# Two blocks of the shared expert moved from ahead of the routed loop to behind it

## The chip, the cores and the metric

The kernel runs on one core of a Trainium2 chip. The metric is the time of one execution on the device, in microseconds (us); the profiler also records one execution with every instruction of the core's engines: TensorE (PE for matmuls, PEld for weight loads), VectorE (DVE), ScalarE (ACT), GpSimd (POOL) and SyncE (SP), and the DMA queues.

## What is computed

The input is 16 batches of 256 rows of 128 numbers (4096 tokens). Four layers follow each other, each with a layer norm ahead and a residual sum: a linear attention, a mixture of experts, a softmax attention with 16 heads, and the same mixture of experts once more. The mixture of experts, cut to what matters:

```python
router_probs = softmax(x @ gate_w + gate_b)
expert_values, expert_indices = top_k(router_probs, k=2)
h = gelu(x @ ew1[e] + eb1[e]);  y = h @ ew2[e] + eb2[e]      # for the two experts of each row
moe_out = sum over the two of weight * y
return x + gelu(x @ sh_w1 + sh_b1) @ sh_w2 + sh_b2 + moe_out   # the shared expert takes every row
```

The inner width is 512, and there are 8 experts.

## The kernel before, in words

Each engine has an instruction list written out by hand, in `build`; waits on counters (semaphores) tie the lists together, and nothing reorders them. The change touches the first pass through the mixture of experts, `moe_blocks(0)` on each engine, and in it the place of the shared expert's work.

The **shared expert** is computed in 16 blocks of 256 rows. Block n is four steps: `up_shared(n)` on PE (12 matmuls that the profile lists under L932 with `xT,w1s`), a gelu on ACT (L1553), `down_shared(n)` on PE (16 matmuls in 32 bit, L1091, and two for the bias, L1094), and `result_shared(n)` on DVE, which adds the result to `xres` (L2090).

The **routed experts** are computed in 39 blocks of 256 sorted rows. To know which rows belong to a block, the kernel inverts the list of places: for eight groups of tiles DVE makes one-hot tables (L2171, L2173), ACT multiplies one of them by the token numbers (`number` on ACT, L1598), and PE multiplies the two and sums over the groups in the bank `IDX` (`number` on PE, L932 with `oneblk,onerow`; a matmul with zeros closes the sum). DVE turns the sum into `tok_i` (L2189). From there POOL gathers the rows, two indirect DMAs for each block (`fetch_rows`, L768); PE transposes them (`turn`, L1116), ACT copies them to `xg` (L1579), PE runs `up_routed` (L932 with `xg,w1s`), ACT the gelu, DVE the split into two halves of 16 bit (L2157, L2159), PE `down_routed` (L1076), DVE writes the result to `yst` (L2219) and SP stores it to DRAM. PE transposes block n + 3 and runs the first half of block n + 2 while block n is finished, and POOL's buffers hold four blocks.

The constant `AHEAD[0]`, in the code `m.ahead`, says how many of the 16 shared blocks are computed **ahead of the routed loop**, in `inverse_beside_shared`, woven between the steps of the inversion. The others follow **behind the last routed blocks**; that stretch is called the ramp here. Two of its `up_shared` stand between the last three routed blocks. In the ramp POOL waits until every routed result is stored and then gathers the two results of each token (`fetch_y`, L782), batch by batch; DVE adds them to `xres` (`combine_gathered`, L2364). DVE does batch 0 between the shared results 12 and 13, and batch 1 behind shared result 14; then it goes on to the layer norm of the softmax attention for the first four tiles (L2325 to L2379), which PE's next transposes (`next_turns`, L1213) wait for. Batches 2 and 3 follow in the start of the attention.

In `inverse_beside_shared` on PE the first transpose, `turn(0, 0, 0)`, stands in front of the last `down_shared` of the blocks ahead. It waits for POOL's gather of block 0.

Of the kernel before, what the change touches and what calls it, by code (L numbers as in the profile page):

```python
# [34 lines left out]
def build(nc, x, W_q, W_k, W_v, qkv_w, qkv_b, out_w, out_b, gate_w, gate_b, sh_w1, sh_b1, sh_w2,  # L35
# [13 lines left out]
    REST = NBLK - 4 * LOOPED  # L49
    NT = NBLK * BT  # L50
    NS = T // BT
    AHEAD = (10, 10)
    RW = 2 * D + 2 * E
    ER = T * P + BR
    NO_ROW = 1 << 20
# [32 lines left out]
    with ctx:  # L88
# [265 lines left out]
        class Moe:  # L354
            def __init__(self, r):
                self.ahead = AHEAD[r]
                if r == 0:
                    self.logits = sem("m0_logits")
                    self.shifted = sem("m0_shifted")
                    self.exp = sem("m0_exp")  # L360
                    self.step = sem("m0_step")
                    self.mask = sem("m0_mask")
                    self.rank = sem("m0_rank")
                    self.onehot = sem("m0_onehot")
                    self.inblk = sem("m0_inblk")
                    self.numbered = sem("m0_numbered")
                    self.index = sem("m0_index")
                    self.tok = sem("m0_tok")
                    self.rows_out = sem("m0_rows_out")
                    self.rows = [sem(f"m0_rows{u}") for u in range(4)]  # L370
                    self.ygath = [sem(f"m0_ygath{u}") for u in range(4)]
                self.up = sem(f"m{r}_up")
                self.gelu = sem(f"m{r}_gelu")
                self.hi = sem(f"m{r}_hi")
                self.split = sem(f"m{r}_split")
                self.down = sem(f"m{r}_down")
                self.y = sem(f"m{r}_y")
                self.turn = sem(f"m{r}_turn")
                self.xg = sem(f"m{r}_xg")
                self.y_out = [sem(f"m{r}_y_out{u}") for u in range(4)]  # L380
                self.half = sem(f"m{r}_half")
                self.last = sem(f"m{r}_last")
# [157 lines left out]
        def turn_of(m, n):  # L540
            return n if n < m.ahead else NBLK + n
# [912 lines left out]
        def _(act):  # L1454
# [60 lines left out]
            def post_std(g):  # L1515
                act.wait_ge(Post.var, g + 1)
                gs = ds(GT * g, GT)
                act.activation(rstd[:, gs], var[:, gs], ACT.Sqrt, bias=epsx[:, 0:1], scale=1.0 / (D * XS * XS))\
                    .then_inc(Post.std, 1)

            def post_hi(g):
                act.wait_ge(Post.norm, g + 1)
                act.activation(group(hl, g)[:, :, 0:D], group(xn, g), ACT.Copy).then_inc(Post.hi, 1)

            def post_copy(o, b):
                act.activation(two(xT, b), o[:, 0:4 * P].rearrange("p (c f) -> p c f", c=CB), ACT.Copy)\
                    .then_inc(Post.xT, 1)
# [9 lines left out]
            def post_exp(p):  # L1537
                act.wait_ge(Post.shifted, p + 1)
                act.activation(part_of(prob, p), part_of(shifted, p), ACT.Exp, scale=1.0 / PS).then_inc(Post.exp, 1)

            def moe_blocks(r):
                m = moe[r]
                if r == 0:
                    act.wait_ge(m.shifted, 1)
                    act.activation(prob[:, :, :], prob[:, :, :], ACT.Exp, scale=1.0 / PS).then_inc(m.exp, 1)
                else:
                    post_std(NG - 1)

                def gelu(q, u, e):
                    act.wait_ge(m.up, q + 1)  # L1550
                    for c in range(CH):
                        f = slice(c * BR, (c + 1) * BR)
                        last = act.activation(h32[:, u % 2, f], HB[u % 2][:, f], ACT.Gelu_apprx_tanh,  # L1553
                                              bias=b1T[:, ds(e * CH + c, 1)], scale=1.0 / PS)
                    last.then_inc(m.gelu, 1)

                def gelu_shared(n):
                    q = turn_of(m, n)
                    if m.ahead <= n < m.ahead + 2:
                        act.wait_ge(m.split, NBLK - 1 + n - m.ahead)  # L1560
                    elif n >= 2:
                        act.wait_ge(m.down, q - 1)
                    gelu(q, q, E)

                def gelu_routed(n, u, e):
                    if isinstance(n, int) and n < 2:
                        act.wait_ge(m.down, m.ahead + n - 1)
                    else:
                        act.wait_ge(m.split, n - 1)
                    gelu(m.ahead + n, u, e)  # L1570

                def experts(n, k):
                    return nc.values_load_multi_w_load_instructions(
                        bexp_i[0:1, ds(n, k)], engines=[mybir.EngineType.Activation], min_val=0, max_val=E - 1,
                        skip_runtime_bounds_check_because="VectorE kept it within 0 and E - 1")[1]

                def copy_out(n, u):
                    act.wait_ge(m.turn, n + 1)
                    act.activation(xg[:, u, :], TB[u % 2][:, 0:2 * BR], ACT.Copy).then_inc(m.xg, 1)  # L1579


                act.activation(warm[:, :], eps[:, 0:1], ACT.Gelu_apprx_tanh)
                def last_group_beside_shared():
                    first = GB * (NG - 1)
                    post_hi(NG - 1)
                    gelu_shared(0)
                    for b in range(first, NBATCH):
                        act.wait_ge(Post.turned, b - first + 1)
                        post_copy(TB[b % 2], b)
                    for n in range(1, m.ahead):  # L1590
                        gelu_shared(n)
                        if n == 5:
                            post_exp(2)

                def number(g):
                    act.wait_ge(m.inblk, g + 1)
                    for c in range(4):
                        last = act.activation(oneblk[:, g % 2, c, :, :], oneblk[:, g % 2, c, :, :], ACT.Copy,  # L1598
                                              scale=ids_c[:, 4 * g + c:4 * g + c + 1])
                    last.then_inc(m.numbered, 1)  # L1600

                def inverse_beside_shared():
                    tables = {4: (0,), 5: (1, 2), 6: (3,), 7: (4, 5), 8: (6, 7)}
                    for n in range(m.ahead):
                        for g in tables.get(n, ()):
                            number(g)
                        gelu_shared(n)

                if r == 0:
                    inverse_beside_shared()  # L1610
                else:
                    last_group_beside_shared()
                copy_out(0, 0)
                copy_out(1, 1)
                es = experts(0, 2)
                gelu_routed(0, 0, es[0])
                copy_out(2, 2)
                gelu_routed(1, 1, es[1])
                with act.Fori(0, LOOPED) as i:
                    es = experts(4 * i + 2, 4)  # L1620
                    for u in range(4):
                        n = 4 * i + u
                        copy_out(n + 3, (u + 3) % 4)
                        gelu_routed(n + 2, u, es[u])
                gelu_routed(NBLK - 1, 2, experts(NBLK - 1, 1)[0])
                for n in range(m.ahead, NS):
                    gelu_shared(n)
# [139 lines left out]
            std(1)  # L1767
            norm(1)
            moe_blocks(0)
            next_first()  # L1770
            attention(attn_start, attn_body, attn_end)
            moe_blocks(1)


# [810 lines left out]
```

## Time and profile before

| what | value |
|---|---|
| median of three runs (lowest, highest) | 798.38 us (792.3, 799.54) |
| the profiled execution, its own time | 797.57 us |
| its span, from the first instruction to the last | 795.8 us |
| busy share of the span: PE, DVE, ACT, POOL | 83%, 79%, 67%, 61% |
| mean granted clock of TensorE | 0.931 of full speed |

The profiled execution lies 0.81 us below the median, and its span 1.77 us below its own time. All times of the trace count from the span's start. The first pass through the mixture of experts lies between about 102 us and 286 us: up to 134 us the routing and its inversion, up to 265 us the routed blocks, then the ramp. A busy share is an average over all stages, so a stage is read from its own instructions and waits.

### The profile page before, as it was taken

To read this page: it belongs to the slowest core of one execution; us is meant where nothing else is said; L and a number is where in the kernel's file an instruction comes from. 1 tells how busy PE (TensorE), PEld (TensorE's weight loads), DVE (VectorE), ACT (ScalarE), POOL (GpSimd) and SP (SyncE) were. 2 spreads that over 40 slices of the span, in tenths; PEclk is the share of its full clock that TensorE was granted. 3 is DMA by queue.
4 is the path that set the end of the run, shared out by engine and by line. 5 is a ranking of instruction groups with operands and counts; after the bars stand their busy time and mean duration, and the time that the engine had idled before them with its cause. 6 is when DMAs were issued, how large, how long until landed. Compare 5 with 4: busy or idle time off the path is not lost.

```text
span 795.8 us, 22802 instructions
## 1 busy us (share of the span) xinstructions
PE 662.3 (83%) x7807; PEld 477.1 (60%) x7808; DVE 625.8 (79%) x1404; ACT 534.4 (67%) x1288; POOL 482.6 (61%) x504
## 2 busy tenths in 40 slices
PE   0655599899999958988898989899979899999991
PEld 0433488798998932333343444443448779898891
DVE  7799886777777368999998999889855367787838
ACT  4865867666766453887886889878864566666640
POOL 4998602788884378676087736027877637777730
PEclk9999599999999975999997999989988989999996
DMA  6231300233325111010000100000112322222236
GB/s 209 60 100 33 106 2 11 69 84 89 87 84 73 46 44 37 5 33 23 2 2 27 29 2 2 2 2 23 51 54 83 91 64 76 89 81 87 70 113 211
DMA packets 52521, 46.88 MB, mean 59 GB/s; under 512 B 8787, under 2 KB 44795, under 8 KB 52456
## 3 DMA queue, kind: packets, MB, share of 16 engines
q1 hardware_dynamic: 43368, 28.02, 12.1%
q0 software_dynamic: 9088, 17.98, 8.2%
q8 instruction: 42, 0.69, 0.4%
q14 instruction: 23, 0.19, 0.1%
HBM read 26.76 MB, written 20.13 MB: 59 GB/s over the span
## 4 chain that ended last, share of the span: by engine, by line
PE 32%; DVE 25%; POOL 20%; issue 9%; ACT 8%; DMA 3%; SPq 1%; DVEq 0%; ACTq 0%; POOLq 0%
PE ps L932 17%; POOL scratch L768 11%; DVE mx L2411 10%; PE ps L1076 7%; POOL rows L870 7%; PE ps L1333 3%; DVE xres L2285 2%; PE ps L1091 2%; ACT xn L1466 2%; DVE hlo L2404 1%; PE ps L1116 1%; DVE hhi L2398 1%; ACT scratch L1684 1%; DVE stats L1786 1%; PE ps L1346 1%
## 5 line engine op out<-in xcount | busy, mean ns | idle before, releaser
L1553 ACT ACTIVATE h<-ps,b1T 128x256 f32<-128x256 f32 x440 | 171.7, 478 | 50.0 <-PE ps L932 46.4
L2411 DVE TENSOR_REDUCE mx<-ps 128x2 f32<-128x512 f32 x256 | 171.2, 683 | 18.2 <-PE ps L932 17.2
L1684 ACT ACTIVATE scratch<-ps 128x512 f32<-128x512 f32 x256 | 152.8, 615 | 38.8 <-PE ps L932 37.4
L768 POOL DMA_INDIRECT scratch<-rows,tok_i x78 | 92.3, 1184 | 58.8 <-DVE tok_i L2189 35.3
L932 PE MATMUL ps<-xg,w1s 128*128 128x256 f16 x936 | 117.1, 276 | 12.1 <-issue 9.6
L1076 PE MATMUL ps<-w2s,hhi 128*128 x1248 | 117.3, 219 | 0.0
L881 POOL DMA_INDIRECT ytok<-yst,didx x78 | 89.1, 1142 | 43.8 <-DVE yst L2219 22.7
L932 PE MATMUL ps<-kst,qst 32*128 32x256 f16 x512 | 98.6, 288 | 18.3 <-DVE mx L2411 15.5
L932 PEld LDWEIGHTS ps<-xg,w1s 128*128 x936 | 88.0, 99 | 26.2 <-issue 16.1
L1579 ACT ACTIVATE xg<-ps 128x512 f16<-128x512 f16 x78 | 46.6, 597 | 80.2 <-PE ps L1116 80.1
L2159 DVE SCALAR_TENSOR_TENSOR hlo<-h,hhi 128x1024 f16<-128x1024 f32 x78 | 95.6, 1225 | 2.7
L932 PE MATMUL ps<-hlo,kst 32*128 32x256 f16 x512 | 95.2, 282 | 1.9 <-ACT scratch L1684 1.8
L1076 PEld LDWEIGHTS ps<-w2s,hhi 128*128 128x128 f16 x1248 | 86.3, 98 | 0.1
L782 POOL DMA_INDIRECT gy<-ysorted,slot_i x64 | 62.8, 981 | 38.0 <-DMA ysorted<-yst 18.5
L1076 PE MATMUL ps<-w2s,hlo 128*128 x624 | 85.8, 219 | 0.0
L1333 PE MATMUL ps<-scratch,vx 128*32 128x256 f32 x1024 | 84.4, 403 | 1.3 <-ACT h L1689 0.7
L870 POOL DMA_INDIRECT rows<-hl,slot_i x64 | 63.2, 988 | 19.8 <-issue 18.5
L932 PEld LDWEIGHTS ps<-kst,qst 32*128 32x128 f16 x512 | 29.6, 93 | 75.4 <-DVE mx L2411 47.5
L2157 DVE TENSOR_SCALAR hhi<-h 128x1024 f16<-128x1024 f32 x78 | 54.3, 696 | 16.1 <-ACT h L1553 12.9
L1091 PE MATMUL ps<-w2f,h 128*128 128x128 f32 x512 | 65.1, 282 | 0.6 <-ACT h L1553 0.4
L2219 DVE SCALAR_TENSOR_TENSOR yst<-ps,b2s 128x256 f32<-128x256 f32 x78 | 33.1, 425 | 40.1 <-PE ps L1076 40.0
L1091 PEld LDWEIGHTS ps<-w2f,h 128*128 128x128 f32 x512 | 61.3, 196 | 1.3 <-ACT h L1553 0.7
(318 smaller groups left out, 1366.0 us busy)
## 6 DMA issues: line engine op xcount, KB each, us to landing
gy<-rows SPq DMA_DIRECT2D x39, 136.0 KB, 2.2
ysorted<-yst SPq DMA_DIRECT2D x39, 128.0 KB
h<-in_L_ffn_ew SPq DMA_DIRECT2D x16, 256.0 KB, 3.0
scratch<-ytok SPq DMA_DIRECT2D x16, 256.0 KB, 3.1
xres<-in_L_attn_a_x SPq DMA_DIRECT2D x4, 512.0 KB, 5.4
rows<-hl SPq DMA_DIRECT2D x4, 512.0 KB, 3.1
out_x<-xres SPq DMA_DIRECT2D x3, 512.0 KB, 4.3
scratch<-rows,tok_i POOLq DMA_INDIRECT x78
```

The costliest lines, as they stand in the source:

```text
L768: pool.indirect_dma_start(grow[:, BT * (f % 4) + t, :], None, rows_dram, bass.IndirectOffsetOnAxis(ap=tok_i[:, n:n + 1], axis=0))\
L782: pool.indirect_dma_start(gy[:, f % 4, TOPK * c + k, :], None, y_dram, bass.IndirectOffsetOnAxis(ap=slot_i[:, k, t:t + 1], axis=0))\
L870: pool.indirect_dma_start(region_dram, bass.IndirectOffsetOnAxis(ap=slot_i[:, k, t:t + 1], axis=0), hl[:, t, :], None).then_inc(moe[0].row ...
L881: pool.indirect_dma_start(ytok_dram, bass.IndirectOffsetOnAxis(ap=didx[:, u, t:t + 1], axis=0), yst[:, u, t, :], None, bounds_check=most, ...
L932: return pe.matmul(o, a, b, start=start, stop=stop)
L1076: last = pe.matmul(YB[u % 2][:, t, :], h[:, u % 2, at:at + P], w, start=(c, k, t) == (0, 0, 0), stop=(c, k, t) == (CH - 1, 2, BT - 1), ski ...
L1091: pe.matmul(YB[q % 2][:, t, :], h32[:, q % 2, at:at + P], w2f[:, c * D:(c + 1) * D], start=(c, t) == (0, 0), stop=False, skip_group_check= ...
L1333: last = pe.matmul(ps[32 * hh:32 * hh + 32, 4, n * SEQ:(n + 1) * SEQ], vx[:, u, kc, 4 * (2 * jp + n) + hh, :], prb[:, (4 * g + hh) % 8, n ...
L1553: last = act.activation(h32[:, u % 2, f], HB[u % 2][:, f], ACT.Gelu_apprx_tanh, bias=b1T[:, ds(e * CH + c, 1)], scale=1.0 / PS)
L1684: act.activation(prb[:, (s // 4 * 4 + (s + 2) % 4) % 8, :], ps[:, s % 2, :], ACT.Exp, scale=HD ** -0.5 / (PS * PS))\
L2159: dve.scalar_tensor_tensor(hlo[:, u, :], h32[:, u, :], XS, hhi[:, u, :], ALU.mult, ALU.subtract)\
L2411: dve.tensor_reduce(mx[:, c, j:j + 5:4], ps[:, 2 + s % 2, :].rearrange("p (n k) -> p n k", n=2), AX_X, ALU.max).then_inc(Att.mx, 1)
```

## The change

`AHEAD[0]` becomes 8, so that shared blocks 0 to 7 are computed ahead of the routed loop and 8 to 15 behind it. The second pass keeps 10. ACT's table of which group is numbered beside which shared block named block 8, which is no longer there; groups 6 and 7 are now numbered behind the loop over the blocks, with the same instructions.

```diff
-    AHEAD = (10, 10)
+    AHEAD = (8, 10)
...
                 def inverse_beside_shared():
-                    tables = {4: (0,), 5: (1, 2), 6: (3,), 7: (4, 5), 8: (6, 7)}
+                    tables = {4: (0,), 5: (1, 2), 6: (3,), 7: (4, 5)}
                     for n in range(m.ahead):
                         for g in tables.get(n, ()):
                             number(g)
                         gelu_shared(n)
+                    for g in (6, 7):
+                        number(g)
```

No instruction is added or taken away; some change their place. PE's list at the end of the inversion, the difference between the kernel before (-) and after (+):

```order
 L1094 MATMUL ps<-bt,ones 128x128 x2
-L932 MATMUL ps<-oneblk,onerow 128x78 x8
-L932 MATMUL ps<-xT,w1s 128x256 x12
-L932 MATMUL ps<-oneblk,onerow 128x78 x8
+L932 MATMUL ps<-oneblk,onerow 128x78 x16
 L932 MATMUL ps<-zero 128x78
-L1091 MATMUL ps<-w2f,h 128x128 x8
-L1094 MATMUL ps<-bt,ones 128x128 x2
-L932 MATMUL ps<-xT,w1s 128x256 x12
-L1091 MATMUL ps<-w2f,h 128x128 x8
-L1094 MATMUL ps<-bt,ones 128x128 x2
 L1116 MATMUL ps<-ident,scratch 128x128 x4
```

One `up_shared` no longer stands between the last two groups, and two `down_shared` and one `up_shared` no longer stand between the closing of the sum and the first transpose of gathered rows (L1116), which now follows the closing directly, with `down_shared(7)` behind it. (L1091 counts 8 here where the trace counts 16, since a matmul in 32 bit leaves two records.)

PE's list behind the last routed block (L1076):

```order
 L1076 MATMUL ps<-w2s,hhi 128x128 x2
+L1091 MATMUL ps<-w2f,h 128x128 x8
+L1094 MATMUL ps<-bt,ones 128x128 x2
+L932 MATMUL ps<-xT,w1s 128x256 x12
+L1091 MATMUL ps<-w2f,h 128x128 x8
+L1094 MATMUL ps<-bt,ones 128x128 x2
+L932 MATMUL ps<-xT,w1s 128x256 x12
 L1091 MATMUL ps<-w2f,h 128x128 x8
```

Two pairs of `down_shared` and `up_shared` come in there, ahead of the six `down_shared` and four `up_shared` that stood there.

DVE's list in the ramp, before, from the last routed result on, and behind it the same place after:

```order
L2219 SCALAR_TENSOR_TENSOR yst<-ps,b2s 128x256
L2090 SCALAR_TENSOR_TENSOR xres<-ps,xres 128x256 [waits m0_down,ln_added] x3
L2364 SCALAR_TENSOR_TENSOR xres<-gy,wtop,xres 128x128 [waits m0_ygath0,m0_y]
...
L2090 SCALAR_TENSOR_TENSOR xres<-ps,xres 128x256 [waits m0_down,ln_added] x2
L2364 SCALAR_TENSOR_TENSOR xres<-gy,wtop,xres 128x128 [waits m0_ygath1]
```

After (its lines are numbered two higher):

```order
L2221 SCALAR_TENSOR_TENSOR yst<-ps,b2s 128x256
L2092 SCALAR_TENSOR_TENSOR xres<-ps,xres 128x256 [waits m0_down,ln_added] x5
L2366 SCALAR_TENSOR_TENSOR xres<-gy,wtop,xres 128x128 [waits m0_ygath0,m0_y]
...
L2092 SCALAR_TENSOR_TENSOR xres<-ps,xres 128x256 [waits m0_down,ln_added] x2
L2366 SCALAR_TENSOR_TENSOR xres<-gy,wtop,xres 128x128 [waits m0_ygath1]
```

Two more shared results stand ahead of the sum of batch 0, and with it ahead of all that follows on DVE.

## Rows read from the trace of the kernel before

**Rows 1.** Chain that ended last, 131 to 136 us: start, us, what.

```profile
131.37 0.14 issue
...
133.64 0.25 DVE tok_i L2189
134.17 1.20 POOL scratch L768
```

**Rows 2.** Timeline of PE, 131 to 147 us: start, us, operation, [idle before].

```profile
131.51 0.45 PE L932 MATMUL ps<-oneblk,onerow 128*128 128x78 f16 x8 [0.79 <-ACT oneblk L1598]
131.80 1.47 PE L932 MATMUL ps<-xT,w1s 128*128 128x256 f16 x12
133.11 0.46 PE L932 MATMUL ps<-oneblk,onerow 128*128 128x78 f16 x8
...
133.44 2.02 PE L1091 MATMUL ps<-w2f,h 128*128 128x128 f32 x16
...
138.62 0.39 PE L1116 MATMUL ps<-ident,scratch 128*128 128x128 f16 x4
138.84 2.00 PE L1091 MATMUL ps<-w2f,h 128*128 128x128 f32 x16
...
140.80 0.39 PE L1116 MATMUL ps<-ident,scratch 128*128 128x128 f16 x4
141.69 1.48 PE L932 MATMUL ps<-xg,w1s 128*128 128x256 f16 x12 [0.51 <-issue]
...
145.94 1.48 PE L932 MATMUL ps<-xg,w1s 128*128 128x256 f16 x12 [0.96 <-ACT xg L1579]
```

**Rows 3.** Timeline of POOL and PEld in the same stretch.

```profile
135.67 0.96 POOL L768 DMA_INDIRECT scratch<-rows,tok_i  x1 [0.30 <-issue]
...
140.72 0.96 POOL L768 DMA_INDIRECT scratch<-rows,tok_i  x1 [0.30 <-issue]
...
143.23 0.23 PEld L1116 LDWEIGHTS ps<-ident,scratch 128*128 128x128 f16 x4 [0.34 <-DMA scratch<-rows,tok_i]
```

**Rows 4.** Timeline of ACT and DVE in the same stretch.

```profile
129.99 2.63 ACT L1598 ACTIVATE oneblk<-oneblk,ids_c 128x156 f16<-128x156 f16 x8
...
145.05 0.91 DVE L2157 TENSOR_SCALAR hhi<-h 128x1024 f16<-128x1024 f32 x1 [1.05 <-ACT h L1553]
```

**Rows 5.** Timeline of PE at the last transpose of the routed blocks.

```profile
254.27 0.40 PE L1116 MATMUL ps<-ident,scratch 128*128 128x128 f16 x4 [0.55 <-DMA scratch<-rows,tok_i]
```

**Rows 6.** Granted clock by stretch: stretch, PE busy (count), ..., PEclk, DMA share, GB/s.

```profile
632.00:634.00 2.00, 0.90 (x10) 0.71 (x8) 0.42 (x1) 0.00 (x0) 0.39 (x1) 1.00 0.10 35
...
636.00:638.00 2.00, 1.18 (x9) 0.71 (x10) 0.17 (x1) 0.75 (x2) 0.00 (x0) 0.50 0.86 214
...
642.00:644.00 2.00, 1.89 (x17) 1.41 (x15) 1.45 (x2) 1.69 (x5) 0.00 (x0) 0.92 0.00 0
```

**Rows 7.** Timeline of PE at the start of the second pass's routed blocks.

```profile
636.61 1.17 PE L1116 MATMUL ps<-ident,gy 128*128 128x128 f16 x8 [3.71 <-DMA gy<-rows]
637.99 2.74 PE L932 MATMUL ps<-xg,w1s 128*128 128x256 f16 x12 [0.21 <-ACT xg L1579]
```

**Rows 8.** Timeline of PE in the ramp.

```profile
266.47 1.47 PE L932 MATMUL ps<-xT,w1s 128*128 128x256 f16 x12
...
269.68 1.47 PE L932 MATMUL ps<-xT,w1s 128*128 128x256 f16 x12
...
286.21 1.03 PE L1213 MATMUL ps<-ident,hl 128*128 128x128 f16 x8 [4.76 <-DVE hl L2379]
```

**Rows 9.** Timeline of DVE in the ramp.

```profile
276.37 0.42 DVE L2090 SCALAR_TENSOR_TENSOR xres<-ps,xres 128x256 f32<-128x256 f32 x1 [0.38 <-PE ps L1094]
279.58 0.42 DVE L2090 SCALAR_TENSOR_TENSOR xres<-ps,xres 128x256 f32<-128x256 f32 x1 [2.78 <-PE ps L1094]
280.09 1.27 DVE L2364 SCALAR_TENSOR_TENSOR xres<-gy,wtop,xres 128x128 f32<-128x128 f32 x4
```

**Rows 10.** Chain that ended last, the gather of batch 1's results.

```profile
277.26 2.80 DMA gy<-ysorted,slot_i
```

**Rows 11.** Waits of POOL in the attention, 297 to 545 us: us, times, longest.

```profile
POOL varx L795 <- DVE var L2346: 46.3, 3, 24.1
```

## The prediction

> **What bounds the kernel now.** I read the chain of waits first, then the timelines of the stretches that the change touches, engine by engine, then the granted clock. Three places count.
>
> The first is the end of the inversion. The chain runs from ACT's number tables over PE to `tok_i` and to POOL's first gather at 134.17 us [rows 1]. PE does not pace it: the sum of group 6 starts after 0.79 us of waiting for ACT [rows 2]. From there the gathers decide. POOL issues two for a block, and the second of block 2, issued at 140.72, has its rows used at 143.23, where PE had waited 0.34 us [rows 3]. So from the issue of a block's second gather to its first use it takes 2.51 us. For block 0 that gather is issued at 135.67, which makes its rows ready at 138.18, and PE's first transpose comes at 138.62. Thus the work of the shared expert between the closing of the sum and that transpose (`down_shared(7)`, `up_shared(9)`, `down_shared(8)`, from 133.44 to 138.6) fills a wait that would be there without it. The reader is to see that PE looks full here, and yet not it but POOL sets when the routed blocks begin.
>
> The second is the routed loop. At its end PE waits 0.55 us for the last gather [rows 5]; that is the room which PE has against POOL there, and no more.
>
> The third is the ramp. PE spends 3.21 us on each pair of `up_shared` and `down_shared` (269.68 less 266.47) [rows 8], and DVE follows it, waiting 2.78 us for PE ahead of shared result 14 at 279.58 [rows 9]. That result ends at 280.00. The rows of batch 1, which DVE takes next, are there at 280.06 (277.26 + 2.80) [rows 10], and DVE starts on them at 280.09 [rows 9]. So two chains, PE's shared blocks and POOL's gathers, end in the ramp within 0.1 us of each other, and everything behind, up to PE's `next_turns` at 286.21 after 4.76 us of idling [rows 8], hangs on DVE.
>
> **The change, part by part.**
>
> **Ahead of the gathers.** `up_shared(8)` no longer stands ahead of the sum of group 7. That sum started at 133.11 [rows 2]. Its table is ready at 132.62 (129.99 + 2.63) [rows 4], and from ACT's end to PE's start it takes 0.14 us [rows 1], so it can start at 132.76. `tok_i` and all gathers come 0.35 us earlier. The rest of what is taken away stood behind the closing of the sum and gives `tok_i` nothing.
>
> **The wait of PE.** PE now comes to `turn(0, 0, 0)` at about 133.3 us, and the rows of block 0 are ready at 138.18 - 0.35 = 137.83: PE idles for 4.5 us. Queued behind that wait on PE are `down_shared(7)`, `turn(1, 1, 0)` and `up_routed(0)`. On DVE shared result 7 waits for `down_shared(7)`, and behind it stand the weights and the first split, which had 1.05 us to spare [rows 4]; ACT waits for the transpose.
>
> At full clock PE would need 0.22 us for the transpose and 1.96 for `down_shared(7)` (138.84 to 140.80) [rows 2], and would be ready at 140.0 for block 1, whose rows come at about 140.4. It would enter the loop with the gathers, 0.35 us earlier than before. But the clock will not stay full. In the second pass PE idles 3.71 us ahead of the same transposes [rows 7]; then the granted clock is 0.50 (the lower level, 1.2 GHz) from the first matmul at 636.61 to 642.3 (0.92 in the stretch from 642 to 644) [rows 6], about 5.7 us, and the first 12 matmuls of `up_routed` take 2.74 us in place of 1.48 [rows 7, 2]. The idle time here is a little longer, so I take the same 5.7 us, to 143.5, and half the speed. The transpose then takes 0.44 us and `down_shared(7)` 3.92, to 142.2; the next transpose ends at 142.6; after 0.51 us for the registers [rows 2] `up_routed(0)` begins at 143.15, has 0.4 us of low clock and ends at 144.65; the third transpose and `up_routed(1)` end at 146.2, and with 0.5 us for registers `up_routed(2)`, the first in the loop, starts at 146.7. Before it started at 145.94, held by ACT's `xg` [rows 2]. PE enters the loop 0.75 us late, and 0.55 of that are taken up by its wait at the loop's end [rows 5]. The routed blocks end 0.2 us later than before. Both ends: 0.35 us earlier, if the clock stays or rises at once; and with the low clock through the whole entry `up_routed(0)` ends at 145.8, `up_routed(1)` at 148.8, and the loop begins at 149.3, 3.4 us late, or 2.85 at the end. I take +0.2, as the second pass is the nearest row.
>
> The Trainium skill's page "TensorE: Matmul & The Clock Gate", section "HAM oscillation — how this bites in real kernels", speaks against this change: a TensorE that idles through a wait for DMA is throttled, and the work behind the wait starts cold, at half speed; it advises an order of work that keeps the array warm over such waits. The trace agrees with the fall (0.50 after 3.71 us without a matmul) [rows 6, 7]. By that rule alone all of the work behind the wait up to the loop would be paid double, which is the upper end just given; a rise as early as the second pass shows it makes the +0.2.
>
> **The ramp.** Two pairs come in ahead of what was there: 2 x 3.21 = 6.42 us on PE. Nothing covers them: DVE takes its list in order, so batch 1 stands behind shared result 14, which now comes at 279.58 + 6.42 + 0.2 = 286.2. Batch 1 starts at 286.65 in place of 280.09, 6.56 us later, and with it the layer norm, `next_turns` and the attention. POOL is then early: it waits for DVE's variances. It already does so in the attention, 46.3 us in three waits [rows 11], and is not what paces it. So nothing gives the time back.
>
> **Sum**: 6.42 + 0.2 less 0.06 for the small wait on batch 1, some 6.6 us. Against the profiled execution's own time 797.57 + 6.6 = 804.2; the median is 0.81 above that execution, so I predict 805.0 us, 0.8% above 798.38.
>
> **Rivals.**
>
> **The cold start lasts** (slower by more). The place is the entry of the routed loop, the mechanism is the low clock, and it decides from the point where the clock is still low when `up_routed(1)` begins at about 145 us. For it: the idle time is 4.5 us against 3.71 in the second pass. Against: in the second pass PE's work behind the wait was enough to raise it in 5.7 us. It gives 6.42 + 2.85 - 0.06 = 9.2 us: 807.6. The Trainium skill's page named above states it as its rule for work behind a wait.
>
> **The inversion speeds up as much as the ramp slows** (not slower). If PE paced the tables, 6.42 us less of shared work ahead of the gathers would bring them forward by as much, and the change would be even: 798.4, or less if the ramp hides a part. For it: PE hardly idles there. Against: group 6 waits for ACT [rows 2], and of the work taken away only one `up_shared`, 1.31 us, stood ahead of `tok_i` at all. It decides where the sum of group 7 starts: at 132.8 it is refuted; it would have to come 3 us or more earlier.
>
> **The attention's start takes it back in part.** POOL now gathers batches 2 to 4 while DVE is still at the shared results. If POOL paced the start of the attention, one batch of four gathers, 4 x 1.26 = 5.0 us (140.72 less 135.67 for four gathers) [rows 3], would return: 800.0. Against: POOL's long waits for DVE [rows 11].
>
> **How the numbers follow.** Forecast 0.60, lasting cold start 0.20, even 0.10, given back in part 0.10. A difference of 1% (8.0 us, to 806.4) is about what a measurement of this kernel can tell from no change. The three runs before lie 7.2 us apart, so the forecast's 0.60, which stands 1.4 us below that bound, splits into 0.47 within and 0.13 above; the cold start's 0.20 into 0.17 above and 0.03 within; the partial return lies within; the even case splits into 0.07 within and 0.03 below. Faster 0.03, same 0.67, slower 0.30. The range goes from 799.5, just below the partial return, to 810, the cold start's 807.6 and some of the spread of the runs; it leaves out most of the even case.
>
> **What would show it.** In the trace after: `tok_i` at 133.3 and the first gather at 133.8; PE idle for about 4.5 us with the gather's DMA as the releaser, then granted clock 0.50 to about 143.5; the first `up_routed` of the loop at 146 to 147; eight `down_shared` in the ramp, 3.21 us apart; batch 1 on DVE near 286.6 with PE, not the DMA, as what it waited for last; `next_turns` near 292.8; and the same distances from there to the end. The prediction is wrong if the first gather comes more than a microsecond earlier, if the clock stays low into the loop, or if `next_turns` comes late and the end of the attention does not.

## The result, and the profile after

| | before | changed |
|---|---|---|
| median of ten runs each, taken together (lowest, highest) | 795.68 us (792.01, 799.54) | 804.71 us (799.89, 808.58) |
| the profiled execution, its own time | 797.57 us | 808.24 us |
| its span | 795.8 us | 806.5 us |
| mean granted clock of TensorE | 0.931 | 0.921 |

The ratio is 1.0116, interval 1.0083 to 1.0149: the change makes the kernel 9.2 us slower (0.0116 x 795.68), with an interval of 6.6 to 11.9 us. The time was forecast at 805.0 us, and the median is 804.71. But that agreement is luck, two errors which cancel: the three runs known before had a median of 798.38, more runs of the same kernel one of 795.68, and the rise was forecast at 6.6 us, the lower end of the interval.

The two profiled executions differ by more than the timed ones, 10.7 us. The first thing to find out is how much of that lies in the place of the change. In the trace after, the sum of group 6 already starts at 134.46 us; before it started at 131.51 [rows 2]. Of these 2.95 us, 2.94 are there already when DVE makes the masks of the routing (105.74 us before, 108.68 after), ahead of every instruction that changed its place, so they are scatter and no effect. I therefore read distances between landmarks that both traces have: **D1** from `tok_i` to the last write of `yst` (the routed blocks), **D2** from there to `next_turns` (the ramp), **T** their sum, and **E** from `next_turns` to the end of the span.

| distance, us | before | after | forecast change | change |
|---|---|---|---|---|
| D1, routed blocks | 131.19 | 131.40 | +0.55 | +0.21 |
| D2, ramp | 21.38 | 28.80 | +6.36 | +7.42 |
| E, attention and second pass | 509.59 | 510.07 | 0 | +0.48 |

D1 and E have their own scatter. Over the runs below, kernels with the same instructions in D1 have 129.99 to 131.89 us with eight blocks ahead (five traces) and 130.36 and 131.19 with ten (two), so a change of 0.21 or 0.55 us can't be read from D1. D2 repeats better: 28.80, 28.94 and 28.94 in the three traces with the changed kernel's ramp.

**Front.** The chain of waits after (start, us, what):

```profile
135.57 0.14 issue
135.71 0.50 PE ps L932 x9
136.21 0.02 issue
136.23 0.25 DVE tok_i L2191
136.48 0.28 issue
136.77 1.20 POOL scratch L768
```

From the start of group 6's sum to `tok_i` it takes 1.77 us (136.23 less 134.46); before it took 2.13 (133.64 less 131.51) [rows 1, 2]. So `tok_i` comes 0.36 us earlier, where 0.35 was forecast. PE's timeline in the same stretch and at the last transpose of the routed blocks:

```profile
134.46 0.45 PE L932 MATMUL ps<-oneblk,onerow 128*128 128x78 f16 x8 [0.79 <-ACT oneblk L1598]
135.71 0.45 PE L932 MATMUL ps<-oneblk,onerow 128*128 128x78 f16 x8 [0.80 <-ACT oneblk L1598]
136.00 0.20 PE L932 MATMUL ps<-zero 128*128 128x78 f16 x1
140.77 0.61 PE L1116 MATMUL ps<-ident,scratch 128*128 128x128 f16 x4 [4.57 <-DMA scratch<-rows,tok_i]
141.17 3.29 PE L1091 MATMUL ps<-w2f,h 128*128 128x128 f32 x16
...
144.63 1.47 PE L932 MATMUL ps<-xg,w1s 128*128 128x256 f16 x12
...
148.60 1.48 PE L932 MATMUL ps<-xg,w1s 128*128 128x256 f16 x12 [0.96 <-ACT xg L1579]
...
257.08 0.40 PE L1116 MATMUL ps<-ident,scratch 128*128 128x128 f16 x4 [0.47 <-DMA scratch<-rows,tok_i]
```

PE now waits 4.57 us for block 0's gather. The `down_shared(7)` behind it takes 3.29 us where 2.00 to 2.02 is usual [rows 2]: the clock. The granted clock by stretch (it is the number ahead of the last two):

```profile
136.00:138.00 2.00, 0.20 (x6) 0.06 (x2) 0.24 (x1) 0.00 (x0) 1.20 (x1) 0.76 0.00 0
...
140.00:142.00 2.00, 1.23 (x8) 1.23 (x9) 0.00 (x0) 0.58 (x1) 1.44 (x2) 0.50 0.19 55
142.00:144.00 2.00, 2.00 (x12) 2.00 (x12) 0.00 (x0) 0.01 (x1) 1.65 (x2) 0.54 0.22 66
144.00:146.00 2.00, 2.00 (x24) 1.85 (x23) 1.25 (x4) 0.60 (x1) 1.39 (x3) 1.00 0.11 33
```

It falls to 0.50 (the lower level, 1.2 GHz) and stays there to 143.85, worked out from the 0.54 of its stretch; that is 3.1 us after the first transpose. Yet the first `up_routed` of the loop starts 12.37 us after `tok_i` (148.60 less 136.23); before it was 12.30 (145.94 less 133.64) [rows 1, 2]. In this trace the slow entry is paid out of the time in which PE has no work left there. In the four other traces with the same front it takes 12.34, 12.35, 13.13 and 13.45 us, so the entry is late by between nothing and 1.15 us.

**Ramp.** DVE's timeline around batch 1:

```profile
288.80 0.42 DVE L2092 SCALAR_TENSOR_TENSOR xres<-ps,xres 128x256 f32<-128x256 f32 x1 [2.78 <-PE ps L1094]
289.14 1.31 DVE L2366 SCALAR_TENSOR_TENSOR xres<-gy,wtop,xres 128x128 f32<-128x128 f32 x4
...
291.39 0.17 DVE L2341 TENSOR_TENSOR mean<-stats 128x4 f32<-128x4 f32 x1
...
291.74 1.33 DVE L2345 TENSOR_SCALAR mean<-mean 128x4 f32<-128x4 f32 x1
291.82 1.26 DVE L2346 TENSOR_TENSOR gap<-gap 128x4 f32<-128x4 f32 x1
293.12 0.17 DVE L2348 SCALAR_TENSOR_TENSOR var<-gap,var 128x4 f32<-128x4 f32 x1
```

Shared result 14 waits for PE, and batch 1 directly behind it for nothing, as forecast. Result 14 starts 21.17 us after the last `yst` (267.63); before it was 14.75 (279.58 less 264.83) [rows 9]: +6.42, two pairs to the hundredth. Two rows are new. The small `mean` operation of DVE, whose neighbours of the same size take 0.17 us, takes 1.33 us, and the `gap` operation directly behind it, which overlaps it, 1.26 us. POOL at that time:

```profile
291.13 0.95 POOL L782 DMA_INDIRECT gy<-ysorted,slot_i  x1 [0.30 <-issue]
292.08 0.96 POOL L891 MEMSET hlo<- 128x1024 f16 x1
293.22 0.95 POOL L782 DMA_INDIRECT gy<-ysorted,slot_i  x1 [0.17 <-issue]
```

It clears the buffer `negmax` of the attention (`hlo` by the program's name), behind its 16 gathers for the ramp. That memset ends at 293.04, and DVE's two operations at 293.07 and 293.08. Before, the same operations took 0.17 and 0.15 us and were done by the time of the memset; rows of DVE, then of POOL, in the trace of before:

```profile
282.64 0.17 DVE L2343 TENSOR_SCALAR mean<-mean 128x4 f32<-128x4 f32 x1
282.72 0.15 DVE L2344 TENSOR_TENSOR gap<-gap 128x4 f32<-128x4 f32 x1
```

```profile
290.10 0.98 POOL L891 MEMSET hlo<- 128x1024 f16 x1
```

Counted from the last `yst`, DVE's `mean` operation stood at 17.81 us before and stands at 24.11 now (291.74 less 267.63); the memset stood at 25.27 before (290.10 less 264.83) and stands at 24.45, as the gathers start a little sooner. So the two, 7.5 us apart before, meet.

### The profile page after: what moved, and what is told of

It reads as the page before. It is cut to its first block, busy times and chain, and to the rows that moved or that the text cites. A ratio compares the mean times of both kernels' runs of the same rounds, so it can differ in the third digit from the quotient of the medians.

```text
span 806.5 us, 22802 instructions
## 1 busy us (share of the span) xinstructions
PE 666.9 (83%) x7807; PEld 480.2 (60%) x7808; DVE 627.2 (78%) x1404; ACT 534.5 (66%) x1288; POOL 483.0 (60%) x504
## 4 chain that ended last, share of the span: by engine, by line
PE 35%; DVE 24%; POOL 19%; ACT 9%; issue 9%; DMA 2%; SPq 1%; DVEq 0%; ACTq 0%; POOLq 0%
PE ps L932 17%; POOL scratch L768 11%; DVE mx L2413 9%; PE ps L1076 7%; POOL rows L870 7%; PE ps L1091 3%; PE ps L1333 3%; DVE xres L2287 2%; ACT xn L1466 2%; ACT scratch L1686 1%; DVE hlo L2406 1%; PE ps L1116 1%; DVE hhi L2400 1%; PE ps L1346 1%; DVE stats L1788 1%
## 5 line engine op out<-in xcount | busy, mean ns | idle before, releaser
L1553 ACT ACTIVATE h<-ps,b1T 128x256 f32<-128x256 f32 x440 | 171.8, 478 | 49.4 <-PE ps L932 45.7
L932 PE MATMUL ps<-xg,w1s 128*128 128x256 f16 x936 | 116.8, 275 | 11.9 <-issue 9.4
L1076 PE MATMUL ps<-w2s,hhi 128*128 x1248 | 117.2, 219 | 0.0
L1076 PEld LDWEIGHTS ps<-w2s,hhi 128*128 128x128 f16 x1248 | 86.3, 98 | 0.1
L1076 PE MATMUL ps<-w2s,hlo 128*128 x624 | 85.7, 219 | 0.0
L1091 PE MATMUL ps<-w2f,h 128*128 128x128 f32 x512 | 66.3, 285 | 0.4 <-ACT h L1553 0.2
L1091 PEld LDWEIGHTS ps<-w2f,h 128*128 128x128 f32 x512 | 62.6, 200 | 1.1 <-ACT h L1553 0.5
```

Of the source, the lines that this page charges most:

```text
L932: return pe.matmul(o, a, b, start=start, stop=stop)
L1076: last = pe.matmul(YB[u % 2][:, t, :], h[:, u % 2, at:at + P], w, start=(c, k, t) == (0, 0, 0), stop=(c, k, t) == (CH - 1, 2, BT - 1), ski ...
L1091: pe.matmul(YB[q % 2][:, t, :], h32[:, q % 2, at:at + P], w2f[:, c * D:(c + 1) * D], start=(c, t) == (0, 0), stop=False, skip_group_check= ...
```

## The experiments

Beside each ratio stands the interval; a timed difference is (ratio - 1) x 795.7 or 795.4, the median of before with the kernels concerned. (The ratio is not the quotient of the two medians and can differ from it by 0.2%.) The expectations count D2 from PE's first `down_shared` of the ramp, which stands 0.31 us ahead of the last `yst`; D2 as used here is that much shorter. The theory to test: the front is free, the ramp pays two pairs, and 1.1 to 1.4 us more for the memset.

**The changed kernel once more.** No edit.

> The changed kernel once more, in the same rounds as the other runs. Two distances in its trace are compared, which do not depend on what the stages ahead did: D1 from the start of tok_i to the last routed result on DVE (131.2 us before, 131.4 in the changed kernel's trace) and D2 from the first down_shared of the ramp to next_turns on PE (21.7 us before, 29.1 changed). My theory (the ramp's two blocks stand on DVE's list, 6.4 us, and a stall of about 1.2 us where POOL's memset falls on DVE's short operations; nothing of it ahead of the loop): D1 131 to 132, D2 28 to 29.3, time 7 to 8 us above the kernel before. Rival, that the wait ahead of the loop costs too: D1 133 or more.

Ratio 1.0105 (1.0072 to 1.0138), 804.59 us, a difference of 8.4 us. T is 160.83 (+8.26 against before), E 506.97. The stall is there again, for `mean` and with 1.45 us for `gap` (DVE, then POOL):

```profile
291.45 1.53 DVE L2345 TENSOR_SCALAR mean<-mean 128x4 f32<-128x4 f32 x1
```

```profile
291.98 0.97 POOL L891 MEMSET hlo<- 128x1024 f16 x1
```

E scatters by 3 us between two executions of the same kernel (the mean granted clock of the whole execution is 0.921 in the one and 0.930 in the other); so an effect of 1 us is read from D2, not from the whole time.

**The transpose behind the last shared block.** PE then works on `down_shared(7)` in the wait and not behind it.

```diff
+                        down_shared(n)
                         if n == m.ahead - 1:
                             turn(0, 0, 0)
-                        down_shared(n)
```

> The changed kernel, with the transpose of block 0 behind down_shared(7), so that PE has 2 us of work in its wait for the first gather. My theory (PE's late entry is taken up by its room against POOL): the idle time ahead of the transpose falls from 4.6 to about 2.7 us, the clock falls for a shorter time or not at all, PE enters the loop 0.5 to 1 us earlier, but the gathers set its end: D1 131 us, D2 as in the changed kernel, time within 0.5 us of the changed kernel. Rival, that the idle time and the cold start make the loss: 2 to 3 us faster than the changed kernel.

Ratio 1.0136 (1.0104 to 1.0169), 805.97 us. D1 is 131.20 (131.40 and 131.89 in the two traces of the changed kernel), D2 28.94. PE's timeline, and one stretch with its clock:

```profile
132.90 2.02 PE L1091 MATMUL ps<-w2f,h 128*128 128x128 f32 x16
...
137.70 0.40 PE L1116 MATMUL ps<-ident,scratch 128*128 128x128 f16 x4 [2.67 <-DMA scratch<-rows,tok_i]
...
140.20 0.61 PE L1116 MATMUL ps<-ident,scratch 128*128 128x128 f16 x4 [2.10 <-DMA scratch<-rows,tok_i]
```

```profile
142.00:144.00 2.00, 2.00 (x13) 1.48 (x11) 0.00 (x0) 0.00 (x0) 1.39 (x3) 0.50 0.16 37
```

The idle time is split into 2.67 and 2.10 us, and still the clock falls, at 138.5, and stays at 0.50 until 145.3. The loop's first `up_routed` comes 13.34 us after `tok_i`, not 0.5 to 1 us sooner, as expected, but later than in the changed kernel's two traces (12.37 and 13.13), and D1 shows nothing of it. The whole time is no better. That it is 1.4 us above the changed kernel's, though T (160.14) is not, stays open; the intervals overlap.

**The memset ahead of the gathers.** POOL clears `negmax` before `fetch_y` for the ramp.

```diff
             moe_rows()
+            pool.memset(negmax, 0.0).then_inc(Att.zeroed, 1)
             for f in range(4):
                 fetch_y(f)
-            pool.memset(negmax, 0.0).then_inc(Att.zeroed, 1)
```

> The changed kernel, with POOL's memset of negmax ahead of the gathers of the ramp, in place of between them, so that it no longer falls on DVE's first moments of the attention's layer norm. My theory (the memset holds DVE up): the operation on mean that took 1.33 us takes 0.17, D2 falls by 1.2 us to 27.9, and the gathers start 1 us later, which costs nothing as PE's blocks end later; time 1.2 us below the changed kernel. Rival, that the long operation has another cause: D2 stays at 29.1.

DVE's row, and what POOL did meanwhile:

```profile
290.56 0.17 DVE L2345 TENSOR_SCALAR mean<-mean 128x4 f32<-128x4 f32 x1
```

```profile
290.47 0.96 POOL L782 DMA_INDIRECT gy<-ysorted,slot_i  x1 [0.30 <-issue]
```

The stall is gone: 0.17 us, beside a gather being issued; so it was the memset, not the gathers. The first gather starts 3.55 us after the last `yst`, 0.42 later than in the changed kernel and not 1 us, and that costs nothing in D2. D2 falls from 28.80 and 28.94 to 27.73, by 1.07 to 1.21, and is now 6.35 above before, where the prediction had 6.36. The time is 801.58 us, ratio 1.0084 (1.0052 to 1.0115). Against 1.0105 in the same rounds that is 1.7 us, but the intervals overlap: the trace shows this gain, the timing alone doesn't.

**Twelve ahead.** The kernel before with the constant moved the other way.

```diff
-    AHEAD = (10, 10)
+    AHEAD = (12, 10)
```

> Twelve blocks ahead and four in the ramp, the step the other way. My theory (before, the shared blocks filled the wait for the first gather with 0.4 us to spare, and POOL's gathers end with them in the ramp): the routed blocks begin 5.4 to 6 us later, D1 up to 137, the ramp gains nothing (D2 from PE's first down_shared 21 to 22 us, DVE waits for the gather of batch 1), so 5 to 6 us slower than before, about 0.7%. Rival, that a shared block costs the same on either side: D2 15.3 us and a time within 1 us of before.

Ratio 1.0055 (1.0029 to 1.0081), 800.28 us: slower too. PE's first transpose of a routed block and DVE's two batches in the ramp:

```profile
147.38 0.39 PE L1116 MATMUL ps<-ident,scratch 128*128 128x128 f16 x4
```

```profile
280.82 1.26 DVE L2364 SCALAR_TENSOR_TENSOR xres<-gy,wtop,xres 128x128 f32<-128x128 f32 x4 [7.17 <-DMA gy<-ysorted,slot_i]
...
285.75 1.27 DVE L2364 SCALAR_TENSOR_TENSOR xres<-gy,wtop,xres 128x128 f32<-128x128 f32 x4 [2.99 <-DMA gy<-ysorted,slot_i]
```

The transpose comes 11.4 us after `tok_i` (before 4.98), with no wait ahead of it: PE now paces the entry, and D1 grows by 4.14, more than its scatter of about 2 us. The ramp gives back only 0.82, because DVE waits 7.17 and 2.99 us for POOL's gathers.

**The front alone, and the ramp alone.** Two kernels leave the shared blocks 14 and 15 out of the first pass, so those 512 rows lack the shared expert there. One is the changed kernel (8 ahead, 6 in the ramp), the other the one before (10 ahead, 4 in the ramp). In both, every `NS` that bounds the first pass's shared blocks becomes `NS0`, for example:

```diff
+    NS0 = NS - 2
...
-                for n in range(m.ahead, NS):
+                for n in range(m.ahead, (NS0, NS)[r]):
                     down_shared(n)
```

> The front of the change alone: eight blocks ahead and six in the ramp. It leaves out the shared expert of the last two blocks, 14 and 15, in the first pass, so that the ramp has the six blocks that it had before. My theory (what stood ahead of the loop only filled a wait): time within 0.5 us of the kernel before, although two blocks less are computed; D1 131 to 131.5, D2 21.7. Rival, that the cold start behind the wait costs: 2 to 3 us slower than before. Second rival, that the blocks ahead were on the path: 3 to 6 us faster than before.

> Ten blocks ahead as before and four in the ramp in place of six. It leaves out the shared expert of blocks 14 and 15 in the first pass. My theory (in the ramp PE's blocks and POOL's gathers end together at six blocks, so fewer help nothing): DVE waits for the gather of batch 1, D2 21 to 22 us, time within 0.7 us of before. Rival, that each block of the ramp is on the path: D2 15.3 us and 6.4 us faster.

Front alone: 794.41 us, ratio 0.9985 (0.9961 to 1.001). PE's timeline:

```profile
138.06 0.61 PE L1117 MATMUL ps<-ident,scratch 128*128 128x128 f16 x4 [4.65 <-DMA scratch<-rows,tok_i]
...
146.90 1.48 PE L933 MATMUL ps<-xg,w1s 128*128 128x256 f16 x12 [0.96 <-ACT xg L1580]
```

PE idles 4.65 us, the first `up_routed` of the loop is late by 1.15 us against before (13.45 after `tok_i`), and neither D1 (131.03) nor D2 (21.21, before 21.38) nor the time shows it. So the cold entry costs nothing that can be measured (the interval leaves 0.8 us at most), and what can be measured of the change's cost sits in the ramp.

Ramp alone: 792.48 us, ratio 0.9983 (0.9952 to 1.0014). Two pairs fewer on PE, 6.42 us of its work, and D2 is 21.26, hardly shorter. DVE's two batches:

```profile
275.56 1.26 DVE L2365 SCALAR_TENSOR_TENSOR xres<-gy,wtop,xres 128x128 f32<-128x128 f32 x4 [7.81 <-DMA gy<-ysorted,slot_i]
...
280.55 1.26 DVE L2365 SCALAR_TENSOR_TENSOR xres<-gy,wtop,xres 128x128 f32<-128x128 f32 x4 [3.06 <-DMA gy<-ysorted,slot_i]
```

The gathers take PE's place at once. With six pairs in the ramp the two chains end together, as [rows 9, 10] had them; with four POOL paces it, with eight PE.

**Batch 1 earlier in DVE's list.** The forecast held DVE's order to be what hands PE's delay on. Here batch 1 and the layer norm's sums stand ahead of the last three shared results.

```diff
-                    for n in range(m.ahead, NS - 3):
+                    for n in range(m.ahead, NS - 4):
                         result_shared(n)
                     combine_gathered(0)
-                    result_shared(NS - 3)
-                    result_shared(NS - 2)
+                    result_shared(NS - 4)
                     combine_gathered(1)
...
                 next_var(0)
+                shared_result(0, NS - 3)
                 next_rstd(0)
                 next_rows(0)
-                shared_result(0, NS - 1)
+                shared_result(0, NS - 2)
                 next_lo(0)
+                shared_result(0, NS - 1)
```

> The changed kernel, with DVE's list in the ramp put in the order of what comes ready: batch 1 behind shared result 12, and the shared results 13, 14 and 15 between the steps of the attention's layer norm. PE's and ACT's lists stay. My theory (the cost enters through DVE's order, and what is left is ACT, which does the last gelu ahead of the square root): D2 24.5 to 26 us, 3 to 4.5 us faster than the changed kernel, still 3 to 4 us slower than before. Rival, that PE's two blocks alone set it: D2 28 to 29, no gain.

Ratio 1.0062 (1.0033 to 1.009), 799.75 us; D2 25.33, 3.5 us less than after the change and still 3.95 above before. DVE's timeline, then ACT's:

```profile
280.16 1.26 DVE L2365 SCALAR_TENSOR_TENSOR xres<-gy,wtop,xres 128x128 f32<-128x128 f32 x4
...
282.71 0.17 DVE L2344 TENSOR_SCALAR mean<-mean 128x4 f32<-128x4 f32 x1
...
282.98 0.16 DVE L2347 SCALAR_TENSOR_TENSOR var<-gap,var 128x4 f32<-128x4 f32 x1
...
287.62 0.18 DVE L2353 RECIPROCAL rstd<-rstd 128x4 f32<-128x4 f32 x1 [4.13 <-ACT rstd L1633]
```

```profile
284.32 1.57 ACT L1553 ACTIVATE h<-ps,b1T 128x256 f32<-128x256 f32 x4 [1.64 <-PE ps L932]
...
285.90 1.28 ACT L1641 ACT_TABLE_LOAD   x1
...
287.31 0.28 ACT L1633 ACTIVATE rstd<-var,epsx 128x4 f32<-128x4 f32 x1
```

Batch 1 is early, and now ACT's order is late: the square root of the layer norm stands behind the last gelu, which waits for PE's last `up_shared`, and behind a table load of 1.28 us. On DVE nothing of the delay is left up to the variance: it starts 17.92 us after the last `yst` (282.98 less 265.06), before 18.08 (282.91 less 264.83). All of the 3.95 us that remain are the wait for ACT's square root. The 3.5 us gained are not DVE's order alone: the layer norm now lies 7 us ahead of POOL's memset, which starts at 289.58, so the stall of 1.07 to 1.21 us is gone as well, and the order itself is worth about 2.4.

**The routed end sooner.** The kernel before, with one `up_shared` of the ramp taken out from between the last routed blocks and put behind them, so that their results are stored sooner; batch 1 ahead of shared result 14.

```diff
-                    else:
+                    elif r == 1 or u < 2:
                         up_shared(m.ahead + u - 1)
                     down_routed(NBLK - 3 + u, u, es[u])
+                if r == 0:
+                    up_shared(m.ahead + 1)
...
-                    result_shared(NS - 2)
                     combine_gathered(1)
+                    result_shared(NS - 2)
```

> The kernel before with ten blocks ahead, in which the second up_shared between the last routed blocks stands behind the last of them, so that POOL may gather 1.31 us sooner, and in which DVE takes batch 1 ahead of shared result 14. My theory (two chains end together in the ramp, and both must move): next_turns comes 1.3 us sooner, D2 20.4 us, time 1.3 us below before, which is hardly beyond what is measured. Rival, that one of the two chains does not move: D2 21.7 and no gain.

Ratio 0.9991 (0.9965 to 1.0017), 795.56 us: no difference. D1 is 129.75, 1.44 shorter, but POOL's first gather of the ramp starts 5.39 us after the last `yst` (270.84 less 265.45), where it was 3.62 before (268.45 less 264.83), and D2 grows to 23.20, by 1.82; by the expectation's count it is 22.20, which misses both 20.4 and 21.7. DVE's timeline and POOL's:

```profile
265.45 0.42 DVE L2221 SCALAR_TENSOR_TENSOR yst<-ps,b2s 128x256 f32<-128x256 f32 x1 [0.99 <-PE ps L1076]
...
282.19 1.26 DVE L2366 SCALAR_TENSOR_TENSOR xres<-gy,wtop,xres 128x128 f32<-128x128 f32 x4 [3.34 <-DMA gy<-ysorted,slot_i]
```

```profile
270.84 0.95 POOL L782 DMA_INDIRECT gy<-ysorted,slot_i  x1 [18.89 <-DMA ysorted<-yst]
```

The gain was lost between the last result and the first gather, where the stores land. The store of the last result in the chain that ended last, in this run, then in the trace of before:

```profile
265.90 4.06 DMA ysorted<-yst
```

```profile
265.28 2.29 DMA ysorted<-yst
```

It takes 1.77 us longer, which is nearly all of the 1.82 in D2. Whether that store lands late in every execution, one profile can't tell; it stays open. No kernel tried here that leaves nothing out is faster than the one before.

All of them together, differences from before in us:

| kernel | T | timed |
|---|---|---|
| changed | +7.63 | +9.2 |
| changed once more | +8.26 | +8.4 |
| transpose behind | +7.57 | +10.8 |
| memset first | +6.32 | +6.7 |
| twelve ahead | +3.32 | +4.4 |
| front alone | -0.33 | -1.2 |
| ramp alone | -0.95 | -1.4 |
| batch 1 earlier | +2.75 | +4.9 |
| routed end sooner | +0.38 | -0.7 |

T follows the timed difference within 2.2 us but for one kernel, whose remainder is open as said above.

## Why the prediction was right, and where it was wrong

**Ahead of the gathers: right.** `tok_i` 0.35 us earlier against group 6's sum, measured 0.36; the sum of group 7 was not 3 us early but 0.35, which refutes the rival of an even change.

**The wait of PE and the clock: right in kind, its price not shown.** Idle for 4.5 us forecast, 4.57 and 4.71 measured; clock 0.50 from the first transpose on, for 5.7 us forecast and 3.0 to 5.2 us measured in the five traces with this front. Against `tok_i` the loop's first `up_routed` was forecast 1.1 us late (0.75 and the 0.35 that `tok_i` gains) and is 0.04 to 1.15 us late. Of this, 0.55 us was to be taken up by PE's wait for the last gather [rows 5], and 0.2 to reach the end of the routed blocks. That step is not borne out: the wait is still there in both traces of the changed kernel (0.47 and 0.60 us), and it is missing in the ramp alone, whose front is that of before. Between 152 and 250 us the chain that ended last runs over POOL's gathers before and in the changed kernel's two traces, but over PE's matmuls in the front alone and in the ramp alone. So which of the two paces the routed blocks changes from trace to trace, and a term of 0.2 us can't be told from the scatter of D1. The prediction cited the Trainium skill's page "TensorE: Matmul & The Clock Gate", section "HAM oscillation — how this bites in real kernels", by which work behind such a wait starts cold. The traces agree with the fall, even with an idle time of 2.67 and 2.10 us in two parts; no price shows in the whole time, as the front alone ran at 0.9985 of before. The rival "the cold start lasts" gave 2.85 us more at the end of the routed blocks; measured were 0.21 and 0.70 in D1, and -0.16 in the front alone.

**The ramp: 6.42 us right, the sum wrong.** Eight pairs, 3.21 us apart, put shared result 14 at +6.42, and batch 1 behind it. The step that failed is the one behind that: "POOL is then early: it waits for DVE's variances", from which it was concluded that POOL costs nothing and that the layer norm only shifts. POOL's work between the gathers and that wait, a memset of 0.96 to 0.98 us, is no wait; and DVE's layer norm shifted onto it. With 1.07 to 1.21 us by D2 it is the term that the sum lacked. Its row was in the trace of before, 7.5 us behind the operation that it now meets, and the sum left it out. By that trace alone a shift of 6.4 us brings the two to within 1.1 us and not quite together; a start of the gathers 0.49 us sooner after the last `yst` (3.13 against 3.62 us) and 0.2 to 0.3 less from there to the memset did the rest in all of the three traces with that order of work. So it could have been priced as a risk of about a microsecond, not as a certainty.

This agrees in kind with the Trainium skill, page "SBUF — State Buffer", section "Who interferes with whom": VectorE and GpSimd share a pair of ports that one instruction holds alone, and `tensor_scalar` is among the VectorE operations that can ask for it, while the other engine's fully blocks. Here it is 1.33, 1.53 and 1.53 us in place of 0.17, ending with the memset within 0.03 us. The page lets the first to issue go first; in the three traces DVE's row starts ahead of POOL's memset (by 0.34, 0.53 and 0.53 us) and yet ends with it. As spans on POOL are rough, the order of issue is not settled here. The runs show that the memset is the cause; that it works through the ports, none of them tests.

**The attention gives nothing back: right.** E is 510.07 and 506.97 with the change and 509.59 without; over all kernels that leave nothing out it is 508.5 in the mean of five traces with eight blocks ahead (506.97 to 510.67) and 508.6 in the mean of three with ten or twelve (507.23 to 509.59). POOL's waits for DVE's variances in the attention stay as long (47.5 and 45.7 us, before 46.3 [rows 11]). Nothing of the size of the rival's 5.0 us shows against a scatter of 3 us.

**The sum.** Forecast 6.42 + 0.2 - 0.06 = 6.6. By the two traces of the changed kernel: ramp 7.42 and 7.56, routed blocks 0.21 and 0.70 (within the scatter of D1), `tok_i` -0.36, together 7.3 to 7.9 us, inside the timed interval of 6.6 to 11.9. So the term that was too small is the ramp, 6.36 us forecast and 7.42 to 7.56 measured. That the median was hit all the same is due to the start from 798.38, 2.7 us above what more runs gave.

## What to carry to other kernels

A stretch that is balanced between two chains, as this ramp was between PE and POOL's gathers, loses in both directions: price each direction by what becomes late next, and expect no gain from shortening one of the two. When a chain of small operations on VectorE is shifted, list what GpSimd runs in the new place, not only whether it waits: one memset of 0.97 us there cost 1.07 to 1.21. When a list is put in another order, look which engine's list holds the next wait: with DVE's cured, ACT's kept 3.95 us. TensorE's idle time ahead of its data, 4.6 us with half the clock behind it, cost nothing that could be measured here. Whether an engine that comes late out of a wait makes the end late is asked of what follows, here a loop in which PE and the gathers keep the same pace.

## What was not expected of the hardware

A VectorE operation on 128 x 4 numbers, 0.17 us alone, lasted 1.33, 1.53 and 1.53 us beside a GpSimd memset of 128 x 1024 numbers (0.96 to 0.98 us), and 0.17 us beside the issue of an indirect gather. TensorE's granted clock fell to 0.50 although its wait was broken by a transpose after 2.67 us. It stayed low as long as behind one wait of 4.57 us (138.5 to 145.3, and 137.03 to 143.85), but more of that time fell on work: 5.1 us from the second transpose on, against 3.1 from the first.
